# A graph kernel on one core: 100 of the 196 source row gathers move behind the payload gather, and the work on them goes in column parts

## The chip, the core and the metric

The kernel runs on one core of a Trainium2 chip. A core has five engines with programs of their own: TensorE, VectorE (DVE), ScalarE (ACT), GpSimd (POOL) and the sync engine (SP), which here only starts transfers. They meet through semaphores alone. The metric is the device time of one execution, in microseconds (us); lower is better.

## The reference

Four graph layers follow each other on 100000 nodes with 32 features and 25000 edges (`src`, `dst`; `dst` is sorted). Each layer normalizes, clips at zero, passes messages and adds the result to `x`:

```python
h = jnp.maximum(_layernorm(x, axis=-1), 0.0)
x = x + _L0_gnn_ref(h, src, dst)                      # norm * (sum of norm*h over the edges + norm*h)
h = jnp.maximum(_layernorm(x, axis=-1), 0.0)
x = x + _L1_gnn_ref(h, edge_index, L1_gnn_theta)      # 4 steps of a Laplacian polynomial
h = jnp.maximum(_layernorm(x, axis=-1), 0.0)
x = x + _L2_gnn_ref(h, ..., src, dst, edge_type_86)   # typed messages with a gate, summed at dst
h = jnp.maximum(_layernorm(x, axis=-1), 0.0)
x = x + _L3_gnn_ref(h, src, dst)                      # 10 damped steps
```

In the first of them only nodes that are a source collect messages:

```python
deg = jax.ops.segment_sum(jnp.ones(edge_row.shape[0], dtype=x.dtype), edge_row, num_segments=n)
norm = jax.lax.rsqrt(1.0 + deg)[:, None]
xs = norm * x
agg = jax.ops.segment_sum(xs[edge_col], edge_row, num_segments=n)
return norm * (agg + xs)
```

## The kernel before

Nodes without an edge only need the norms; they are computed for all nodes in dense turns that stream `x` through SBUF. Everything else is done per edge. The 25000 edges lie in 128 partitions with 196 columns each (`EC`), so that a table of rows is 128 x (196 x 32) numbers, 6272 per partition. One indirect DMA of GpSimd fetches the rows of one column, 128 rows, so a gather of all edges is 196 instructions.

The start, engine by engine, in the order of each engine's program:

- VectorE sorts the source keys (first sort), merges them with the destination keys, computes from this where each edge's node ends are, and sends these words through DRAM (lines 600 to 805). It then takes the norm of the destination rows `XD`, writes the payload table `X2T` (line 831, semaphore `pay_ready`), takes the next norm of `XD`, and makes the second sort (`sort_rows` at line 857, semaphore `back_ready`), which gives the way back from the source order. After the reloaded words it starts the first dense turn (line 928), prepares the segments, clears the list area (`l1_zero`), and takes the norm of the source rows `XS` (line 1069), for which it waits for all 196 source gathers.
- Then it waits for the payload, compacts the edges that have to be fetched in later steps into lists (`compact_edges`, a long chain of small instructions with `MAX8` and `MATCH_REPLACE8`), and forms the segment sums (`segment_sums`: 32 scans, a carry through TensorE, and two full-width operations). Lines 1075 to 1078 form the first layer's sum in `XS`, lines 1080 to 1085 write the own table `OWNT` (semaphore `l1_own_ready`), and line 1086 starts the second layer's norm.
- GpSimd gathers the destination rows, waits for `srows_idx` and gathers the source rows (`XS`, line 463), waits for `pay_stored` and `pay_free` and gathers the payload (`PAY`, line 466), waits for `l1_zero` and `l1_own_stored`, and gathers 64 columns of the own table and 64 of the first table (lines 469 and 471), and so on through the layers.
- The sync engine's queue runs in the order of its program: the word transfers, then line 373 (waits for `back_ready`), line 375 (waits for that store), line 377 (waits for `pay_ready`, stores the payload table), then `listed_tables("l1")` with the own table at line 381 and the first table at line 383.
- ScalarE takes the square roots of all norms: each `root(n)` in its program serves n of them in turn.

Nearly every VectorE instruction is chained: `link` makes it raise a semaphore and the next one wait for it. `link.many` does so once for a group.

Of the kernel before, what the change touches and what calls it, by code (L numbers as in the profile page):

```python
# [6 lines left out]
N = 100000  # L7
# [37 lines left out]
assert P * DROWS + TAIL_P * TAIL_C == N  # L45
L2_PARTS = ((0, 100), (100, EC))
L2_TURNS = ((0, 24), (24, EC // 4))
UNROLL = 4
# [4 lines left out]
def build(nc, x, src, dst, etype, theta, w_basis, w_comp, w_self, a1t, a1b, a2t, a2b, rel, out):  # L53
# [29 lines left out]
    with ctx:  # L83
# [117 lines left out]
        def dense_temps(wide, narrow):  # L201
# [73 lines left out]
            src_in dst_in et_in keys_d_in low_ready sorted_ready sorted_stored half_in sorted_in words_ready words_stored words_x_in words_in back_ready back_stored back_in  # L275
            union_in union_out xdst_in srows_idx xsrc_in pay_ready pay_stored pay_free payload_in
            root_in root_out
# [45 lines left out]
        def _(sp):  # L323
# [54 lines left out]

            def listed_tables(lay):
                sp.wait_ge(s[lay + "_own_ready"], 1)  # L380
                sp.dma_start(tables[lay, "own"].rearrange("(p c) w -> p (c w)", p=P), ownt_f).then_inc(s[lay + "_own_stored"], 16)
                sp.wait_ge(s[lay + "_first_ready"], 1)
                sp.dma_start(tables[lay, "first"].rearrange("(p c) w -> p (c w)", p=P), first_f).then_inc(s[lay + "_first_stored"], 16)
# [9 lines left out]

            listed_tables("l1")
            sp.wait_ge(s["s2_ready"], 1)
# [11 lines left out]

            listed_tables("l3")
            sp.wait_ge(s["fits_set"], 1)
# [10 lines left out]
        def _(pool):  # L420
            def gather(dest, table, idx, bound, sm, n=EC, first=0):

                for k in range(first, first + n):
                    G.indirect_dma_start(out=dest(k), out_offset=None, in_=table,  # L424
                                         in_offset=bass.IndirectOffsetOnAxis(ap=idx[:, k:k + 1], axis=0),
                                         bounds_check=bound, oob_is_err=False).then_inc(sm, 16)
# [35 lines left out]
            pool.wait_ge(s["srows_idx"], 1)  # L462
            gather(lambda k: XS[:, k, :], x, icols["srcS"], N - 1, s["xsrc_in"])
            pool.wait_ge(s["pay_stored"], 16)
            pool.wait_ge(s["pay_free"], 1)
            gather(lambda k: PAY[:, k, :], pay_dram, icols["edgeS"], P * EC - 1, s["payload_in"])
            pool.wait_ge(s["l1_zero"], 1)
            pool.wait_ge(s["l1_own_stored"], 16)
            gather(lambda k: OWN1[:, k, :], tables["l1", "own"], owni, P * EC - 1, s["l1_own_in"], GW1)
# [79 lines left out]
        def _(dve):  # L549
# [517 lines left out]
            V.memset(kept[:, 0:kept_w], 0.0).then_inc(s["l1_zero"], 1)  # L1067
            dve.wait_ge(s["xsrc_in"], 16 * EC)
            layernorm(XS, M, OUT)

# [3 lines left out]
            segment_sums(link, PAY[:, :, 0:D], s["carry_in"], s["carry_out"], 1, OUT)  # L1074
            link(tt(OUT, M, bc(col("nsrc")), ALU.mult))
            link(tt(Z, Z, OUT, ALU.add))
            link(tt(Z, Z, bc(col("nsrc")), ALU.mult))
            link(tt(XS, XS, Z, ALU.add))

            link(V.tensor_copy(OWNT[:, :, 0:D], XS))  # L1080
            link(V.tensor_copy(OWNT[:, :, D], col("l3S")))
            link(V.tensor_copy(OWNT[:, :, D + 1], col("dis")))
            link(V.tensor_copy(OWNT[:, :, D + 2], col("src_out")))
            link(V.tensor_copy(OWNT[:, :, D + 4], col("linear")))
            V.tensor_copy(OWNT[:, :, D + 3], col("kn")).then_inc(s["l1_own_ready"], 1)
            layernorm(XS, OUT, Z)
# [21 lines left out]

            dve.wait_ge(s["l1_own_stored"], 16)
            dve.wait_ge(s["l1_own_in"], 16 * GW1)  # L1110
# [308 lines left out]
        def _(act):  # L1419
# [61 lines left out]
            dense_turns(0, EARLY, EARLY_IN)  # L1481
            root(1)

# [165 lines left out]
```

## Time and profile before

| | before |
|---|---|
| median of 3 runs | 4112.67 us (4108.81 to 4113.3) |
| the profiled execution | 4101.0 us |
| its span, first to last instruction | 4099.2 us |
| GpSimd busy | 2518.1 us (61%), 2240 instructions |
| VectorE busy | 1938.2 us (47%), 3685 instructions |
| TensorE busy | 384.9 us (9%) |
| ScalarE busy | 281.0 us (7%) |
| source gathers, 196 on GpSimd | 251.9 us busy, mean 1285 ns |
| payload gathers, 196 on GpSimd | 230.9 us busy, mean 1178 ns |

No engine is busy throughout; what counts is the chain of work that ended last, which the profile follows back from the last instruction. The table's busy shares only say where to look. The times of a row are those of the one profiled execution, counted from its first instruction. An instruction that waits for a semaphore isn't counted as busy; the profile shows its idle time and what ended it.

### The profile page before, as it was taken

What the parts mean: (1) busy time and instruction counts of PE and PEld (TensorE: products, weight loads), DVE (VectorE), ACT (ScalarE), POOL (GpSimd) and SP (SyncE); (2) the same over time, 40 slices, a digit from 0 to 9 for tenths busy, and PEclk for the clock granted to TensorE, in tenths of its full rate; (3) what the DMA queues carried; (4) which work ended last, traced back from release to release, by engine and by line L of the source; (5) the groups of instructions that cost most, each with busy time, mean ns of one, the idle gap of its engine ahead of it and who ended that gap; (6) DMA issues with size and microseconds to landing.
All of it is one profiled execution on the core that took longest, in us unless ns stands there. A gap on an engine that the chain in (4) does not pass through costs nothing.

```text
span 4099.2 us, 15693 instructions
## 1 busy us (share of the span) xinstructions
PE 384.9 (9%) x1643; PEld 140.5 (3%) x1643; DVE 1938.2 (47%) x3685; ACT 281.0 (7%) x1132; POOL 2518.1 (61%) x2240
## 2 busy tenths in 40 slices
PE   0000000000000000000010000374770000000000
PEld 0000000000000000000000000121220000000000
DVE  4139956923952303999860000378779330010010
ACT  0000000100000000111100000132330000000000
POOL 7747873874385577888787777200002847777776
DMA  1000001100110121222000000000001100211221
GB/s 17 12 11 11 18 11 65 36 11 8 67 44 6 30 13 31 61 61 59 28 3 5 5 7 6 3 0 0 0 0 38 40 15 22 12 16 12 12 15 6
DMA packets 82826, 83.83 MB, mean 20 GB/s; under 512 B 47244, under 2 KB 74648, under 8 KB 81480
## 3 DMA queue, kind: packets, MB, share of 16 engines
q0 software_dynamic: 70912, 26.24, 7.5%
q1 hardware_dynamic: 5992, 31.44, 1.9%
q10 hardware_dynamic: 5856, 25.60, 1.7%
q14 instruction: 65, 0.53, 0.0%
q8 instruction: 1, 0.02, 0.0%
HBM read 40.72 MB, written 53.51 MB: 23 GB/s over the span
## 4 chain that ended last, share of the span: by engine, by line
issue 38%; DVE 30%; POOL 13%; another core or an unknown queue 11%; PE 4%; ACT 1%; DMA 1%; DVEq 0%; POOLq 0%; ACTq 0%
POOL out L430 7%; POOL z L424 5%; DVE mf L553 4%; DVE z L553 3%; DVE outs L553 2%; DVE xs L886 2%; DVE pay L902 2%; DVE xs L891 2%; DVE z L1275 1%; DVE st L578 1%; DVE st L574 1%; PE ps L1606 1%; POOL mf L424 1%; DVE pay L553 1%
## 5 line engine op out<-in xcount | busy, mean ns | idle before, releaser
L424 POOL DMA_INDIRECT mf<-l_own_rows,lists x124 | 199.3, 1607 | 694.8 <-DMA l_own_rows<-pay 657.6
L1060 DVE TENSOR_TENSOR_SCAN z<-nsrc,z 128x24 f32<-128x24 f32 x320 | 38.6, 202 | 641.7 <-DMA z<-l_third_rows,nsrc 625.4
L424 POOL DMA_INDIRECT xs<-in_x,i_src x196 | 251.9, 1285 | 106.6 <-issue 62.3
L424 POOL DMA_INDIRECT pay<-payload_by_dst,i_rank x196 | 230.9, 1178 | 122.5 <-issue 62.4
L424 POOL DMA_INDIRECT z<-l_third_rows,nsrc x240 | 239.6, 998 | 86.9 <-issue 73.7
L424 POOL DMA_INDIRECT mf<-x_rows,i_srcX x196 | 250.7, 1279 | 66.9 <-issue 66.9
L1287 DVE CUSTOM_DVE_ANT_0 pay<-pay 128x32 f32<-128x32 f32 x196 | 36.8, 188 | 537.8 <-issue 426.3
L553 DVE TENSOR_TENSOR mf<-mf 128x128 f32<-128x128 f32 (+5 forms) x575 | 171.9, 337 | 210.0 <-remote 145.3
L424 POOL DMA_INDIRECT xd<-x_rows,i_dstX x196 | 233.1, 1189 | 59.7 <-issue 59.7
L430 POOL DMA_INDIRECT out<-outs,i_outS x196 | 200.3, 1022 | 65.5 <-issue 65.5
L424 POOL DMA_INDIRECT xd<-in_x,i_dst x196 | 196.5, 1002 | 65.7 <-issue 65.7
L430 POOL DMA_INDIRECT out<-outs,i_outD x196 | 196.2, 1001 | 59.7 <-issue 59.7
L1275 DVE TENSOR_REDUCE z<-pay 128x512 f32 x196 | 192.4, 1002 | 0.0
L424 POOL DMA_INDIRECT mf<-l_first_rows,lists x124 | 133.5, 1077 | 37.8 <-issue 37.8
L553 DVE TENSOR_TENSOR pay<-ps,pay 128x512 f32<-128x512 f32 x196 | 134.1, 684 | 0.0
L1606 PE MATMUL ps<-pay 64*128 64x512 f16 x196 | 118.6, 605 | 92.4 <-issue 54.7
L1607 PE MATMUL ps<-pay 64*128 64x512 f16 x196 | 123.6, 631 | 0.0
L1596 PE MATMUL ps<-ident,pay 128*86 128x128 f16 x197 | 64.8, 329 | 572.3 <-issue 322.7
L424 POOL DMA_INDIRECT mf<-l_second_rows,nsrc x48 | 54.4, 1134 | 99.3 <-DMA l_second_rows<-mf 85.3
L1426 ACT ACTIVATE sq_out<-sq_in 128x196 f32<-128x196 f32 x16 | 5.9, 366 | 1444.3 <-DVE sq_in L564 1013.0
L430 POOL DMA_INDIRECT out<-mf,lists x60 | 79.5, 1325 | 18.3 <-issue 18.3
L1554 PE MATMUL ps<-ident,small 128*128 128x128 f32 x4 | 1.6, 501 | 900.1 <-DVE small L939 900.1
(417 smaller groups left out, 2592.0 us busy)
## 6 DMA issues: line engine op xcount, KB each, us to landing
z<-in_x ACTq DMA_DIRECT2D x20, 624.0 KB
out<-z ACTq DMA_DIRECT2D x20, 624.0 KB
l_own_rows<-pay SPq DMA_DIRECT2D x2, 3626.0 KB, 10.0
l_first_rows<-mf SPq DMA_DIRECT2D x2, 3234.0 KB, 9.3
l_third_rows<-z SPq DMA_DIRECT2D x10, 384.0 KB
z<-l_third_rows,nsrc POOLq DMA_INDIRECT x240
payload_by_dst<-z SPq DMA_DIRECT2D x1, 3234.0 KB, 9.3
x_rows<-z SPq DMA_DIRECT2D x1, 3234.0 KB
```

Of the source, the lines that this page charges most:

```text
L424: G.indirect_dma_start(out=dest(k), out_offset=None, in_=table, in_offset=bass.IndirectOffsetOnAxis(ap=idx[:, k:k + 1], axis=0), bounds_ch ...
L430: G.indirect_dma_start(out=table, out_offset=bass.IndirectOffsetOnAxis(ap=idx[:, k:k + 1], axis=0), in_=source(k), in_offset=None, bounds_ ...
L553: return V.tensor_tensor(o, a, b, op)
L574: chain(V.tensor_reduce(m, xin, AX.X, ALU.add))
L578: chain(V.tensor_reduce(v, hout, AX.X, ALU.add))
L886: chain(V.tensor_reduce(dst1[b][0:pn, 0:cn], X3, AX.X, ALU.add))
L891: chain(V.tensor_reduce(dst2[b][0:pn, 0:cn], rows(dsq[b][0:pn, 0:w]), AX.X, ALU.add))
L902: chain(V.scalar_tensor_tensor(out=rows(dxc[b][0:pn, 0:w]), in0=rows(dxc[b][0:pn, 0:w]), scalar=0.0, in1=bc(dst1[b][0:pn, 0:cn]), op0=ALU. ...
L1275: V.tensor_reduce(Z[:, bass.ds(t, 1), :], prod[slot].rearrange("p (b o) -> p o b", o=D), AX.X, ALU.add).then_inc(s["l2_done"], 1)
L1596: T.transpose(OTp[b % 2], oh[b], ident16[:])
L1606: T.matmul(PWm[b % 2], xyt[b][0:2 * D, :], w_high, start=True, stop=False)
L1607: T.matmul(PWm[b % 2], xyt[b][0:2 * D, :], w_low, start=False, stop=True)
```

## The change

The source rows are handled in three column parts (96, 80 and 20 columns), the own table in two (176 and 20). GpSimd issues the 96 gathers of the first part where all 196 stood, then the payload gather, and then the other 100. VectorE takes the norm of the first part where that of all stood; after the segment sums it writes the five narrow columns of the own table, takes the norm of the second part, forms the sum and the wide columns of the first 176, takes the norm of the third part, and forms the rest. `layernorm` is the same function with fewer columns. The sync queue stores the own table in two transfers, and GpSimd waits for both. ScalarE serves two more roots.

```diff
+XS_PARTS = ((0, 96), (96, 176), (176, EC))
+OWN_PARTS = ((0, 176), (176, EC))
...
-            def listed_tables(lay):
-                sp.wait_ge(s[lay + "_own_ready"], 1)
-                sp.dma_start(tables[lay, "own"].rearrange("(p c) w -> p (c w)", p=P), ownt_f).then_inc(s[lay + "_own_stored"], 16)
+            def listed_tables(lay, parts):
+                for k, (lo, hi) in enumerate(parts):
+                    sp.wait_ge(s[lay + "_own_ready"], k + 1)
+                    sp.dma_start(tables[lay, "own"].rearrange("(p c) w -> p c w", p=P)[:, lo:hi, :],
+                                 OWNT[:, lo:hi, :]).then_inc(s[lay + "_own_stored"], 16)
...
-            listed_tables("l1")
+            listed_tables("l1", OWN_PARTS)
...
-            listed_tables("l3")
+            listed_tables("l3", ((0, EC),))
...
-            gather(lambda k: XS[:, k, :], x, icols["srcS"], N - 1, s["xsrc_in"])
+
+            def source_rows(part):
+                lo, hi = XS_PARTS[part]
+                gather(lambda k: XS[:, k, :], x, icols["srcS"], N - 1, s[f"xsrc_in{part}"], hi - lo, lo)
+
+            source_rows(0)
             pool.wait_ge(s["pay_stored"], 16)
             pool.wait_ge(s["pay_free"], 1)
             gather(lambda k: PAY[:, k, :], pay_dram, icols["edgeS"], P * EC - 1, s["payload_in"])
+            source_rows(1)
+            source_rows(2)
             pool.wait_ge(s["l1_zero"], 1)
-            pool.wait_ge(s["l1_own_stored"], 16)
+            pool.wait_ge(s["l1_own_stored"], 16 * len(OWN_PARTS))
...
-            dve.wait_ge(s["xsrc_in"], 16 * EC)
-            layernorm(XS, M, OUT)
+
+            def source_norm(part):
+                lo, hi = XS_PARTS[part]
+                dve.wait_ge(s[f"xsrc_in{part}"], 16 * (hi - lo))
+                layernorm(XS[:, lo:hi, :], M[:, lo:hi, :], OUT[:, lo:hi, :], w=hi - lo)
+
+            source_norm(0)
...
-            link(tt(OUT, M, bc(col("nsrc")), ALU.mult))
-            link(tt(Z, Z, OUT, ALU.add))
-            link(tt(Z, Z, bc(col("nsrc")), ALU.mult))
-            link(tt(XS, XS, Z, ALU.add))
-
-            link(V.tensor_copy(OWNT[:, :, 0:D], XS))
             link(V.tensor_copy(OWNT[:, :, D], col("l3S")))
             link(V.tensor_copy(OWNT[:, :, D + 1], col("dis")))
             link(V.tensor_copy(OWNT[:, :, D + 2], col("src_out")))
             link(V.tensor_copy(OWNT[:, :, D + 4], col("linear")))
-            V.tensor_copy(OWNT[:, :, D + 3], col("kn")).then_inc(s["l1_own_ready"], 1)
+            link(V.tensor_copy(OWNT[:, :, D + 3], col("kn")))
+
+            def first_layer(lo, hi):
+                xs, z, o, norm = XS[:, lo:hi, :], Z[:, lo:hi, :], OUT[:, lo:hi, :], bc(col("nsrc")[:, lo:hi], D)
+                link(tt(o, M[:, lo:hi, :], norm, ALU.mult))
+                link(tt(z, z, o, ALU.add))
+                link(tt(z, z, norm, ALU.mult))
+                link(tt(xs, xs, z, ALU.add))
+                V.tensor_copy(OWNT[:, lo:hi, 0:D], xs).then_inc(s["l1_own_ready"], 1)
+
+            source_norm(1)
+            first_layer(*OWN_PARTS[0])
+            source_norm(2)
+            first_layer(*OWN_PARTS[1])
             layernorm(XS, OUT, Z)
...
-            root(1)
+            root(3)
```

## Rows read from the trace of the kernel before

**Rows 1.** The chain that ended last, in order of time: start, us, what.

```profile
850.82 130.23 issue
...
1014.92 14.76 DVE z L946 x32
...
1175.03 43.35 issue
```

**Rows 2.** GpSimd's timeline: start, us, instruction, idle before it and its releaser.

```profile
311.92 0.99 POOL L424 DMA_INDIRECT xs<-in_x,i_src  x1 [44.33 <-DVE i_src L708]
...
444.04 6.93 POOL L424 DMA_INDIRECT xs<-in_x,i_src  x1 [0.30 <-issue]
...
625.13 0.99 POOL L424 DMA_INDIRECT xs<-in_x,i_src  x1 [0.30 <-issue]
...
686.23 0.99 POOL L424 DMA_INDIRECT pay<-payload_by_dst,i_rank  x1 [60.12 <-DMA payload_by_dst<-z]
...
978.54 1.00 POOL L424 DMA_INDIRECT pay<-payload_by_dst,i_rank  x1 [0.30 <-issue]
```

**Rows 3.** The sync queue's timeline.

```profile
674.09 0.32 SPq L373 DMA_DIRECT2D source_ends<-mf  x1
...
676.15 0.43 SPq L377 DMA_DIRECT2D payload_by_dst<-z  x1
1076.26 0.32 SPq L381 DMA_DIRECT2D l_own_rows<-pay  x1
```

**Rows 4.** VectorE's timeline in the second sort.

```profile
551.99 4.19 DVE L553 TENSOR_TENSOR mf<-mf 128x128 f32<-128x128 f32 x16
...
599.04 0.50 DVE L553 TENSOR_TENSOR mf<-mf 128x128 f32<-128x128 f32 x2 [2.30 <-remote]
```

**Rows 5.** Busy time by stretch: stretch, length, busy (instructions) per engine, PEclk, DMA share, GB/s.

```profile
556.18:633.33 77.15, 0.00 (x0) 0.00 (x0) 18.42 (x68) 0.00 (x0) 53.79 (x54) 1.00 0.08 12
633.33:673.76 40.43, 0.00 (x0) 0.00 (x0) 37.67 (x136) 0.00 (x0) 0.00 (x0) 1.00 0.00 0
120.00:180.00 60.00, 0.00 (x0) 0.00 (x0) 12.04 (x44) 0.00 (x0) 43.79 (x44) 1.00 0.08 12
981.00:1015.00 34.00, 2.65 (x7) 1.68 (x7) 27.73 (x108) 0.00 (x0) 0.00 (x0) 1.00 0.00 0
1015.00:1045.00 30.00, 0.63 (x2) 0.50 (x2) 29.17 (x36) 0.00 (x0) 0.00 (x0) 1.00 0.00 0
...
2052.20:2077.70 25.50, 0.59 (x2) 0.50 (x2) 5.33 (x20) 0.00 (x0) 19.51 (x20) 1.00 0.04 3
```

**Rows 6.** VectorE's timeline, wide operations on 196 and on 100 columns.

```profile
821.44 6.69 DVE L553 TENSOR_TENSOR outs<-xs,st 128x6272 f32<-128x6272 f32 x1
...
1044.07 6.69 DVE L553 TENSOR_TENSOR outs<-mf,nsrc 128x6272 f32<-128x6272 f32 x1
...
2081.51 3.49 DVE L553 TENSOR_TENSOR z<-mf,st 128x3200 f32<-128x3200 f32 x1
```

**Rows 7.** GpSimd's timeline at the first and the last of these.

```profile
821.65 7.36 POOL L424 DMA_INDIRECT pay<-payload_by_dst,i_rank  x1 [0.30 <-issue]
...
2081.71 4.16 POOL L424 DMA_INDIRECT xd<-x_rows,i_dstX  x1 [0.30 <-issue]
```

**Rows 8.** VectorE's timeline: small instructions beside a long run of transfers.

```profile
1468.02 2.66 DVE L1060 TENSOR_TENSOR_SCAN z<-nsrc,z 128x24 f32<-128x24 f32 x23 [39.33 <-DMA z<-l_third_rows,nsrc]
...
1483.58 0.18 DVE L1061 COPY lists<-z 128x32 f32<-128x32 f32 x1 [6.11 <-remote]
...
2053.24 0.16 DVE L553 TENSOR_TENSOR small<-small,kp 128x1 f32<-128x1 f32 x1 [1.05 <-DVE small L1023]
```

**Rows 9.** GpSimd's timeline, the last gather that released VectorE at 1468.02.

```profile
1461.67 1.00 POOL L424 DMA_INDIRECT z<-l_third_rows,nsrc  x1 [0.30 <-issue]
```

**Rows 10.** GpSimd's timeline, the first own gather.

```profile
1087.05 3.60 POOL L424 DMA_INDIRECT mf<-l_own_rows,lists  x1 [107.51 <-DMA l_own_rows<-pay]
```

**Rows 11.** The head of the page.

```profile
span 4099.2 us, 15693 instructions
```

More of the change, by code:

```diff
@@ L275, in build @@
             src_in dst_in et_in keys_d_in low_ready sorted_ready sorted_stored half_in sorted_in words_ready words_stored words_x_in words_in back_ready back_stored back_in
-            union_in union_out xdst_in srows_idx xsrc_in pay_ready pay_stored pay_free payload_in
+            union_in union_out xdst_in srows_idx xsrc_in0 xsrc_in1 xsrc_in2 pay_ready pay_stored pay_free payload_in
             root_in root_out
@@ L1107, in _ @@
                                                 op0=ALU.mult, op1=ALU.add))
-            dve.wait_ge(s["l1_own_stored"], 16)
+            dve.wait_ge(s["l1_own_stored"], 16 * len(OWN_PARTS))
             dve.wait_ge(s["l1_own_in"], 16 * GW1)
```

## The prediction

> **What bounds the kernel now.** I read the chain that ended last first, then the queues around its largest step. The chain (in order of time) has one long hole before the first layer: from 850.8 to 981.0 us VectorE has nothing to do and waits for the last of the 196 payload gathers [rows 1]. So the question is what sets the end of that gather. GpSimd's own timeline answers it: the source gathers run from 311.9, the payload gather starts only at 686.2 after 60.1 us of idling, and its last instruction ends at 979.5 [rows 2]. What it idled for is on the sync queue: that queue stores the payload table at 676.2, right behind the two transfers that belong to the second sort (674.1), because line 377 stands behind lines 373 and 375 in its program [rows 3]. Hence the source gathers do not hold back the payload gather by occupying GpSimd. The second sort on VectorE does, by ending late.
>
> The sort ends late because of the source gathers, though. Until 556 its compare instructions run at 4.19 us for 16; at 599 the same pair of instructions is preceded by 2.30 us of waiting [rows 4]. The busy table by stretch makes it plain: from 556.2 to 633.3 VectorE finishes 68 instructions in 77.2 us beside 54 gathers, and from 633.3 to 673.8, with GpSimd idle, 136 in 40.4 us. The first sort shows the same state: 44 instructions and 44 gathers in 60 us [rows 5]. I call it lockstep: about one small VectorE instruction for each gather.
>
> After the payload the chain runs through VectorE without a break up to the own table, whose store starts at 1076.3 [rows 3], then through 64 own gathers on GpSimd.
>
> **Part 1, the gathers leave the sort: a gain.** With 96 source gathers left in front, GpSimd is done with them at 451.0 (the 96th starts at 444.0 and takes 6.93) [rows 2], a hundred us ahead of the lockstep. The 68 instructions then go at the clean rate, 40.43/136 = 0.297 us each, 20.2 us in place of 77.2: 57.0 us saved [rows 5]. The store, the payload gather and the early dense turn move up together, so what they do to each other stays. Payload gather starts at 629.2. Bounds: 50 (some lockstep remains) to 59.
>
> **Part 2, the first norm is narrower: a gain.** The norm of the source rows runs beside the payload gather. A 196-column VectorE operation of 6.69 us [rows 6] holds a gather for 7.36 us instead of 1.0 [rows 7]; three of the norm's five wide operations do so, 17.3 us in all. For 96 columns an operation takes 3.36 us: between 6.69 us for 196 columns and 3.50 us for 100 (3200 elements) [rows 6] lie 0.0333 us per column and a constant of 0.16. A 3.49 us operation held a gather 4.16 us [rows 7], so three hold it some 7.5 us in sum: 9.8 us saved. Bounds 5 to 12. The payload gather ends at 979.5 - 57.0 - 9.8 = 912.7. Its landing is a new matter: with GpSimd stopped, VectorE went on 1.5 us after the last gather; with further transfers behind it, a gather issued at 1461.7 released VectorE at 1468.0, 5.3 us after its end [rows 2, 8, 9]. Here 100 gathers follow, so VectorE starts at 918, not 914.
>
> The Trainium skill bears on this price. Its page "SBUF — State Buffer", section "Who interferes with whom", says that VectorE and GpSimd share one port pair under an exclusive lock, but infers that tensor_tensor takes only the read side, while writing descriptors needs the write side, so that it should not stall such DMAs. By that, part 2 would save nothing. The 7.36 us gather speaks against it, and I go by the row.
>
> **Part 3, 100 gathers beside the compaction: the large unknown.** Behind the payload GpSimd issues 80 and 20 gathers at once. VectorE meanwhile has the list compaction and the segment sums, 142 instructions up to the first full-width operation and 63 us when GpSimd is silent (981.0 to 1044.1) [rows 5, 6]. The nearest rows are two. The second compaction, beside gathers, ran cleanly at first and fell into lockstep near 2053; from there on it did 20 instructions in 25.5 us beside 20 gathers [rows 5, 8]. And where VectorE came out of an idle time beside a long unbroken run of transfers, 23 scans went cleanly and the rest did not; the copy behind them then waited 6.11 us [rows 8]. The state here is the second one: VectorE has idled some 140 us beside gathers. So I take 23 clean instructions (7 us, to 925), then 1.32 us each, the mean of 1.275 and 1.364 [rows 5]. The 100 gathers end at 913 + 132 = 1045; VectorE has then done 23 + 91 = 114. Behind the source gathers the lockstep lasted 7 us more (626.1 to 633.3, [rows 2, 5]), about 10 instructions; the last 18 scans take 14.76/32 = 0.46 us each [rows 1], 8.3 us. With 0.9 for the carry, two full-width operations (13.5) and the five narrow table copies that now stand here (5 x 0.36 = 1.8), VectorE reaches the norm of part 1 at 1076.5. Both parts have landed by then.
>
> **Part 4, what of the norm and sum is now on the path.** Before, from 1044.1 to 1076.1, four full-width operations, a copy and five narrow ones. Now, in order: norm of 80 columns, 5 x 2.82 + 2.0 = 16.1; sum of 176 columns, 4 x 6.02 + 3.1 = 27.3 (0.1 for the gaps); norm of 20 columns, 5 x 0.83 + 1.4 = 5.5; its sum, 3.9. Together 52.8, from 1076.5 to 1129.3. That is 53.2 later than 1076.1. The extra ScalarE roots (two) have an idle engine.
>
> **Part 5, the own table in two stores.** The sync queue waits twice; behind it stand only the first table and the x2 table, which come later anyway. The first 176 columns are on their way since 1120, so GpSimd is released some 3.3 us after the last part instead of the 11.0 us between 1076.1 and 1087.1 [rows 10], and puts two or three own gathers ahead of the next blocking operation: 3.3 us back. VectorE then waits 43 us for own gathers as before [rows 1], so GpSimd carries this difference to the end, and all that follows shifts as a block.
>
> **The sum.** 53.2 - 3.3 = 50 us later. The profiled execution took 4101.0 us with a span of 4099.2 [rows 11]; it would become 4151. The median shown is 4112.67, 11.7 above it; the prediction for the median is 4112.7 + 50 = 4163. Between a lockstep rate of 1.2 and 1.4 us this case gives 4148 to 4176.
>
> **Rivals.** (B) The lockstep sets in late, as in the second compaction, say after 95 of the 142 instructions; the delay of the last 45 (30 to 45 us) is hidden, because VectorE would wait for part 1 anyhow. Then GpSimd decides: 80 gathers at 1.30 us (104) and 11.5 us under the two full-width operations end at 1028.4, land at 1033.7; norm and sum go to 1077; part 2, held up by these same operations, lands near 1086; its norm and sum end at 1095.4: 19.3 - 3.3 = 16 us later, 4129. For it speaks that in [rows 8] the clean time was long; against it, that VectorE was busy before that. The same page and section of the Trainium skill support B: an operation with at most one SBUF input outside the two-port modes does not contend, and the loser of the lock waits for one instruction only. By this rule the maxima and matches of the compaction would run clean and the time would be B's; the sort's 2.30 us waits beside gathers of 1.0 us do not agree with it.
>
> (C) Faster. Place: the stretch 913 to 1034 on GpSimd. Neither the landing (3.8) nor the two full-width operations (11.5) cost what I charge, and no lockstep delays VectorE beyond part 1. Part 1 lands at 1018.5, the own table is complete at 1071.3, and with the 3.3 and a clean start of the sort (1) the end comes 9 us sooner: 4104, 0.2% faster. It decides only if both charges are nearly nought; the rows of a blocked gather speak against it [rows 7]. A larger gain needs 80 gathers in less than 70 us, which the rhythm of 1.30 excludes.
>
> (D) The change doesn't do what it says: the sort stays slow for another reason than the source gathers. Then part 1 is lost, 57 us: about 4180 to 4220. Against it stands the clean rate as soon as GpSimd stops [rows 5].
>
> **Chances.** The case forecast 0.51, B 0.25, C 0.12, about equal (B with only one of C's two relieved) 0.09, D 0.03. Faster by over 0.2% 0.12, within 0.2% 0.09, slower by over 0.2% 0.79; 0.2%, some 8 us, is about what a measurement of this kernel can tell from no change. The range takes in B, the equal case and the upper end of the lockstep case: 4107 to 4178.
>
> **What would show it.** Part 1: last sort instruction near 617, payload store near 619, payload gather from 629. Part 2: its last gather near 912. Part 3: compaction instructions 1.2 to 1.4 us apart from about 925, first full-width sum near 1061; in B, near 966 to 1010, with an idle wait for the source rows up to 1034. Part 4: own table complete at 1129 (B: 1095). I am wrong if the compaction runs clean beside the gathers, or if the payload gather does not start 57 us sooner.

## The result, and the profile after

The changed kernel takes 4155.7 us (median of 7 runs, 4152.4 to 4172.0), the kernel before, on the same chips, 4110.8 us (8 runs, 4103.5 to 4116.2). The medians differ by 45 us. The ratio, which compares the means of these runs, is 1.0117, its 95% interval 1.0103 to 1.0132: some 48 us slower. The profiled execution took 4151.3 us with a span of 4149.6, 50.4 more than [rows 11].

First the sync queue of the kernel after (start, duration, queue, line, operation, out<-in), to be read against [rows 3]:

```profile
618.04 0.43 SPq L379 DMA_DIRECT2D payload_by_dst<-z  x1
1121.68 9.79 SPq L384 DMA_DIRECT2D l_own_rows<-pay  x2
```

The payload table is stored 58.1 us earlier (676.15 before). The own table is later: the row joins both of its stores, of which the second goes out only when its columns are complete, at 1131.2 (1076.3 before, one store). Between the payload's store and the own table's lies the loss.

GpSimd's timeline after, against [rows 2]: the last source gather of part 0, the first and last payload gather, the first of the late gathers, and the first own gather (in brackets the idle time before it and who ended it).

```profile
443.68 7.51 POOL L428 DMA_INDIRECT xs<-in_x,i_src  x1 [0.30 <-issue]
628.11 0.99 POOL L428 DMA_INDIRECT pay<-payload_by_dst,i_rank  x1 [176.91 <-DMA payload_by_dst<-z]
909.58 1.00 POOL L428 DMA_INDIRECT pay<-payload_by_dst,i_rank  x1 [0.30 <-issue]
910.88 0.99 POOL L428 DMA_INDIRECT xs<-in_x,i_src  x1 [0.30 <-issue]
1134.29 0.99 POOL L428 DMA_INDIRECT mf<-l_own_rows,lists  x1 [93.10 <-DMA l_own_rows<-pay]
```

GpSimd idles 176.9 us ahead of the payload gather, 60.1 before. The 100 late gathers follow at once and are through at 1041.2.

VectorE's timeline after:

```profile
912.20 0.34 DVE L1088 CAST i_rank<-pay 128x196 int32<-128x196 f32 x1 [136.80 <-DMA pay<-payload_by_dst,i_rank]
...
918.18 0.35 DVE L993 MATCH_REPLACE8 st<-st 128x200 f32<-128x200 f32 x1
919.89 0.37 DVE L992 MAX8 st<-st 128x8 f32<-128x200 f32 x1 [1.36 <-issue]
921.29 0.09 DVE L993 MATCH_VALUE_LOAD st<-st 128x8 f32 x1 [1.03 <-DVE st L992]
921.37 0.35 DVE L993 MATCH_REPLACE8 st<-st 128x200 f32<-128x200 f32 x1
924.09 0.37 DVE L992 MAX8 st<-st 128x8 f32<-128x200 f32 x1 [2.37 <-remote]
...
938.09 0.20 DVE L567 TENSOR_SCALAR sq_out<-sq_out 128x64 f32<-128x64 f32 x1 [1.21 <-DVE sq_out L567]
939.50 0.20 DVE L567 TENSOR_SCALAR sq_out<-sq_out 128x64 f32<-128x64 f32 x1 [1.22 <-DVE sq_out L567]
...
1062.96 6.69 DVE L564 TENSOR_TENSOR outs<-ps,head 128x6272 f32<-128x6272 f32 x1 [0.73 <-PE ps L1581]
...
1078.25 2.82 DVE L585 TENSOR_REDUCE st<-xs 128x80 f32<-128x2560 f32 x1
...
1131.04 6.68 DVE L585 TENSOR_REDUCE st<-xs 128x196 f32<-128x6272 f32 x1
```

VectorE starts 68.9 us earlier than before (981.1). Its first 20 instructions run cleanly, the last of them at 918.2; then MAX8, value load and replace, a group that took 0.87 us, come every 4.2 us, and single instructions every 1.40 us. Each still takes its own time (MAX8 0.37 us); the delay stands ahead of it. The next table gives this by stretch (length, then busy time and number of instructions of TensorE, its weight load, VectorE, ScalarE and GpSimd, the clock, the transfers' share and GB/s):

```profile
556.18:613.00 56.82, 0.00 (x0) 0.00 (x0) 52.92 (x193) 0.00 (x0) 0.00 (x0) 1.00 0.00 0
920.00:1041.00 121.00, 2.65 (x7) 1.68 (x7) 22.19 (x87) 0.00 (x0) 92.82 (x93) 1.00 0.09 13
```

In the second sort, with no gather beside it, 193 instructions in 56.8 us (0.29 each); in the compaction 87 in 121 us (1.39 each) beside 93 gathers.

The own table balances the account. I take it as complete where the instruction behind its last copy starts: at 1131.04 in place of 1076.08. The sort gives back 58.1 us. The payload gather with its narrower norm gives 10.8 (from the payload store to VectorE's start 294.2, before 305.0). From VectorE's start to the first full-width sum it now takes 150.8 us, before 49.5 (981.11 to 1030.61): 101.3 lost. From there to the complete own table 68.1, before 45.5: 22.6 lost. -58.1 - 10.8 + 101.3 + 22.6 = +55.0. The own gathers have landed at 1269.5 in place of 1218.5, +51.0, and the span ends +50.4. So close an agreement at the end is partly chance: from the complete own table to the end the traces of this document took between 3018.6 us (this one) and 3046.2 (the one with 36 gathers paced), before 3023.1. Further down, therefore, the time of the own table is what separates two orders, not a single span. (The kernel with paced scatters changes what comes behind and stands outside of this.)

### The profile page after: what moved, and what is told of

Read it like the earlier page. It is cut to its first block, busy times and chain, and to the rows that moved or that the text cites. A ratio compares the mean times of both kernels' runs of the same rounds, so it can differ in the third digit from the quotient of the medians.

```text
span 4149.6 us, 15720 instructions
## 1 busy us (share of the span) xinstructions
PE 384.4 (9%) x1643; PEld 140.5 (3%) x1643; DVE 1941.8 (47%) x3708; ACT 281.7 (7%) x1134; POOL 2466.4 (59%) x2240
## 4 chain that ended last, share of the span: by engine, by line
DVE 33%; issue 26%; POOL 18%; another core or an unknown queue 14%; PE 5%; ACT 1%; DMA 1%; POOLq 0%; DVEq 0%; ACTq 0%
POOL out L434 7%; POOL mf L428 7%; DVE mf L564 5%; POOL z L428 5%; DVE z L564 3%; DVE pay L913 2%; DVE xs L897 2%; DVE xs L902 1%; PE ps L1629 1%; DVE outs L564 1%; DVE z L1298 1%; PE ps L1630 1%; DVE st L589 1%; DVE st L585 1%
## 5 line engine op out<-in xcount | busy, mean ns | idle before, releaser
L428 POOL DMA_INDIRECT pay<-payload_by_dst,i_rank x196 | 220.1, 1123 | 239.3 <-DMA payload_by_dst<-z 176.9
L428 POOL DMA_INDIRECT xs<-in_x,i_src x196 | 210.5, 1074 | 104.4 <-issue 59.4
L1449 ACT ACTIVATE sq_out<-sq_in 128x196 f32<-128x196 f32 x18 | 6.6, 366 | 1513.6 <-DVE sq_in L575 1513.6
L1465 ACT ACTIVATE pay<-pay 128x1248 f32<-128x1248 f32 x48 | 59.6, 1242 | 308.1 <-DVE pay L564 219.0
```

The source lines that it names most:

```text
L1465: S.activation(dsq[b][0:pn, 0:w], dxc[b][0:pn, 0:w], ACT.Square).then_inc(s["dense_sq"], 1)
```

## Experiments

**What each part costs.** Three kernels take the change apart. The column parts alone, all 196 source gathers ahead of the payload gather again:

```diff
             source_rows(0)
+            source_rows(1)
+            source_rows(2)
             pool.wait_ge(s["pay_stored"], 16)
...
-            source_rows(1)
-            source_rows(2)
```

> The column parts alone: all 196 source gathers stand ahead of the payload gather as before, norm and sum are cut as in the change. My theory: the second sort stays slow (payload store at 676), VectorE starts at 970.3 (10.8 us earlier, from the narrower norm), 49.5 us clean, 13.4 us of segment sums, 1.8 of narrow copies and 52.8 of norm and sum: own table complete at 1088, 12 us later than before, less 3.3: +8.6 us, 4119 (4113 to 4126). Rival (the parts cost nothing, all of the loss is the gathers'): 4100.

The change without the 100 late gathers:

```diff
-            source_rows(1)
-            source_rows(2)
...
-                dve.wait_ge(s[f"xsrc_in{part}"], 16 * (hi - lo))
+                if part == 0:
+                    dve.wait_ge(s[f"xsrc_in{part}"], 16 * (hi - lo))
```

> The changed kernel without the 100 late gathers (columns 96 to 195 of the source rows are never fetched, so their norm and what follows from it is computed from what lies in the buffer); everything else stays. My theory: VectorE starts at 912.2, first full-width sum at 961.7 (49.5 us, as 981.1 to 1030.6 before), own table complete near 1030; against the kernel before that is 46 us and 3.3 us from the two stores: 49.6 us less, 4061 (4054 to 4068). Rival (the column parts and the second sort, not the gathers, make the loss): the time stays above 4110.

The change with the late gathers held until the compaction is through:

```diff
+            pool.wait_ge(s["compacted"], 1)
             source_rows(1)
             source_rows(2)
...
             compact_edges(PAY[:, :, D], col("send"), wt)
+            V.memset(small[:, 1:2], 0.0).then_inc(s["compacted"], 1)
```

> The changed kernel, but GpSimd starts the 100 late gathers only when the list compaction is through. My theory (small VectorE instructions go one per gather while GpSimd issues an unbroken run of indirect gathers): the compaction runs clean, from 912.2 to 946 (33.8 us, as 981.1 to 1014.9 before) instead of to 1042; the gathers run from 946, the 80 of part 1 land near 1065, VectorE waits idle for them, and part 2 lands near 1115, so the own table is complete near 1124 in place of 1131 and the time is about 4149 (4142 to 4158). Rival (the compaction is slow in the changed kernel for a reason of its own, for instance after the narrower norm): it still takes some 125 us, the gathers begin only near 1040, and the time is above 4220.

Measured against the kernel before on the same chip (its median there 4118.6 us, 19 runs): parts alone 4123.7 us, ratio 1.0003 (0.9980 to 1.0025); without the late gathers 4073.7, 0.9864 (0.9823 to 0.9904); held back 4172.7, 1.0122 (1.0062 to 1.0183). The first lies in the range that was expected; the other two lie above theirs (4054 to 4068, 4142 to 4158). The intervals are wide, so the traces carry the reading. VectorE's start, the first full-width sum and the complete own table (the row behind its last copy), first with the parts alone:

```profile
973.87 0.34 DVE L1088 CAST i_rank<-pay 128x196 int32<-128x196 f32 x1 [136.88 <-DMA pay<-payload_by_dst,i_rank]
...
1023.78 6.69 DVE L564 TENSOR_TENSOR outs<-ps,head 128x6272 f32<-128x6272 f32 x1 [0.73 <-PE ps L1581]
...
1091.86 6.68 DVE L585 TENSOR_REDUCE st<-xs 128x196 f32<-128x6272 f32 x1
```

without the late gathers:

```profile
939.05 0.34 DVE L1087 CAST i_rank<-pay 128x196 int32<-128x196 f32 x1 [136.75 <-DMA pay<-payload_by_dst,i_rank]
...
988.84 6.69 DVE L562 TENSOR_TENSOR outs<-ps,head 128x6272 f32<-128x6272 f32 x1 [0.72 <-PE ps L1580]
...
1056.93 6.68 DVE L583 TENSOR_REDUCE st<-xs 128x196 f32<-128x6272 f32 x1
```

and with the gathers held back:

```profile
915.76 0.34 DVE L1089 CAST i_rank<-pay 128x196 int32<-128x196 f32 x1 [136.62 <-DMA pay<-payload_by_dst,i_rank]
...
965.53 6.69 DVE L565 TENSOR_TENSOR outs<-ps,head 128x6272 f32<-128x6272 f32 x1 [0.73 <-issue]
...
1061.93 2.82 DVE L586 TENSOR_REDUCE st<-xs 128x80 f32<-128x2560 f32 x1 [81.08 <-DMA xs<-in_x,i_src]
...
1116.24 0.82 DVE L586 TENSOR_REDUCE st<-xs 128x20 f32<-128x640 f32 x1 [10.75 <-DMA xs<-in_x,i_src]
...
1125.71 6.68 DVE L586 TENSOR_REDUCE st<-xs 128x196 f32<-128x6272 f32 x1
```

In all three the first full-width sum comes 49.8 to 49.9 us after the start: without gathers beside it the compaction is as quick as before. The late gathers are what slows it. From start to own table it is 118.0 us with the parts alone and 117.9 without the late gathers, 23 more than the 95.0 before, less 10.8 that the narrow norm gives ahead of the start: the column parts cost 12 us at the own table, as expected. (With the parts alone the own table stands 15.8 us later, 3.7 of them because the payload was stored that much later in this execution.)

In the profile without the late gathers all stands 26.8 us later from the payload store on, 644.9 against 618.0, though the edit does not touch this stretch. It is the lockstep again, this time beside the last of the 96 early gathers. First this profile, where it has set in, then the kernel after, whose VectorE is through with the same work at 422:

```profile
410.00:440.00 30.00, 0.00 (x0) 0.00 (x0) 11.70 (x25) 0.00 (x0) 23.13 (x23) 1.00 0.08 13
```

```profile
400.00:420.00 20.00, 0.00 (x0) 0.00 (x0) 19.08 (x41) 0.00 (x0) 15.73 (x15) 1.00 0.08 12
```

The words that VectorE prepares here leave at 449.4 in place of 421.9. So the lockstep can set in during one execution where it does not in another.

Held back, the gathers leave the compaction clean, but VectorE then idles 81.1 and 10.8 us for them, and the own table is complete 5 us earlier than in the change. So 100 gathers behind the payload cost 101 us (218.8 less 117.9), and holding them back gives only 9 us of it back (1125.71 - 915.76 = 210.0 from start to own table): GpSimd's time for them, 130 us in the change, stands between payload and own table. This run doesn't divide the 101 us, since it makes GpSimd wait 36.5 us for the compaction; the run with 36 paced gathers below does.

**What the lockstep hangs on.** Four kernels, all with the order of the kernel before. At most two gathers outstanding, destination and source:

```diff
                 for k in range(first, first + n):
+                    if ring:
+                        sm = s[ring[k % len(ring)]]
+                        if k >= len(ring):
+                            pool.wait_ge(sm, 16 * (k // len(ring)))
```

> The kernel before, but of the destination and of the source gathers at most two are outstanding: each waits on one of two semaphores, taken in turn, for the landing of the gather two before it. Theory (a): lockstep comes from transfers piling up in GpSimd's queue; with two outstanding it is gone, the first sort needs about 1/3 of its time beside the gathers, and the time falls by 60 us or more. Theory (b): it comes from GpSimd's writing of each gather's descriptors holding VectorE's port, whatever the queue's depth; then one instruction per gather stays, and the time is the same or up to 20 us longer (the gathers' interval grows from 1.30 to about 1.4).

The same with three semaphores, `ring` of length 3:

> As the kernel with two outstanding gathers (destination and source gathers of the kernel before), but with three semaphores in turn, so that a gather waits for the landing of the one three before it. A gather lands about 1.5 us after its 1.0 us on GpSimd, so at 1.30 us apart the third before it has already landed: hardly any wait, interval 1.30 to 1.35. Theory (a), GpSimd's gathers leave VectorE room only if there are gaps between them: with the interval back near 1.30 the lockstep is back, the payload store stands near 676 and the time near that of the kernel before. Theory (b), the wait instruction itself breaks the run, however short it is: VectorE does some 190 instructions from 60 to 120 us as with two outstanding, the payload store stands near 517 or earlier, and GpSimd ends its three gathers some 60 us sooner than with two outstanding.

One outstanding:

```diff
+                    if depth and k - first >= depth:
+                        pool.wait_ge(sm, 16 * (k - first - depth + 1))
```

> The kernel before, but each destination and each source gather waits for the landing of the one before it, so they go 2.6 us apart. Theory (a), gaps: no lockstep, VectorE does some 190 instructions or more from 60 to 120 us and the payload store stands near 500; GpSimd then sets the end, with 392 x 2.6 = 1020 us before the payload gather: some 4450 us. Rival, one instruction per gather whatever their distance: VectorE does 23 instructions in that minute and the first sort takes twice as long as before.

And two tiny fills ahead of each gather, no wait for a landing:

```diff
+            def beat():
+                if beats[0]:
+                    pool.wait_ge(s["beat"], beats[0])
+                G.memset(idle[:, 3:4], 0.0).then_inc(s["beat"], 1)
+                beats[0] += 1
...
+                    if beating:
+                        beat()
+                        beat()
```

> The kernel before, but ahead of each destination and source gather GpSimd does two small fills of one column of its own, in sequence, and waits for no landing. The gathers' interval grows from 1.30 to some 1.5 to 1.7. Theory (a), gaps: no lockstep, as with two outstanding gathers (payload store before 530). Rival, what matters is that a gather's transfers have landed before the next is issued: lockstep as before, now at the longer interval, 60/1.6 = 38 VectorE instructions from 60 to 120 us, payload store after 700.

The first sort is the cleanest place to read them. The stretch from 60 to 120 us, columns as above (with the fills GpSimd's 93 instructions are 31 gathers and 62 fills). The kernel before:

```profile
60.00:120.00 60.00, 0.00 (x0) 0.00 (x0) 11.28 (x42) 0.00 (x0) 46.11 (x46) 1.00 0.09 13
```

two outstanding, then three, then one, then the tiny fills:

```profile
60.00:120.00 60.00, 0.00 (x0) 0.00 (x0) 55.83 (x192) 0.00 (x0) 38.01 (x38) 1.00 0.09 16
```

```profile
60.00:120.00 60.00, 0.00 (x0) 0.00 (x0) 12.10 (x45) 0.00 (x0) 45.99 (x47) 1.00 0.10 13
```

```profile
60.00:120.00 60.00, 0.00 (x0) 0.00 (x0) 55.81 (x193) 0.00 (x0) 18.91 (x19) 1.00 0.06 11
```

```profile
60.00:120.00 60.00, 0.00 (x0) 0.00 (x0) 55.86 (x192) 0.00 (x0) 38.57 (x93) 1.00 0.09 15
```

The interval of the destination gathers is, first to last start over 195: two outstanding (332.25 - 8.70)/195 = 1.66 us; three (267.07 - 8.70)/195 = 1.32; one (643.76 - 8.70)/195 = 3.26; tiny fills (395.21 - 8.86)/195 = 1.98; before (266.60 - 8.70)/195 = 1.32. Where it is 1.32, VectorE does about one instruction per gather, wait instructions or not; where it is 1.66 or more, VectorE runs free, and whether the pause comes from a landing or from a fill makes no difference. So a semaphore wait alone does nothing, one instruction per gather is no rule for gathers further apart, and no gather has to wait for a landing: pauses of GpSimd between gathers are enough. What a pause changes isn't separated here: gathers further apart are also fewer in flight at a time. Some sizes were missed. One outstanding makes the interval 3.26, not 2.6, stores the payload table at 827.8, not near 500, and takes 4739 us, not 4450. The fills make it 1.98, not 1.5 to 1.7, and the payload table is stored at 579.7, not before 530. In both the norm of the destination rows waits for the last destination gather.

The rhythm of 1.3 us alone doesn't make the lockstep either. Before it sets in, VectorE runs at full rate beside the same unbroken gathers, here in the second sort of the kernel before:

```profile
530.00:556.00 26.00, 0.00 (x0) 0.00 (x0) 24.20 (x89) 0.00 (x0) 19.90 (x21) 1.00 0.08 13
```

It is 89 instructions beside 21 gathers, and only from 556 on 68 beside 54 [rows 5]. What starts it wasn't found.

The gain in the sorts is large. With two outstanding the payload table is stored here:

```profile
517.30 0.43 SPq L377 DMA_DIRECT2D payload_by_dst<-z  x1
...
1089.28 0.32 SPq L381 DMA_DIRECT2D l_own_rows<-pay  x1
```

159 us earlier than in [rows 3]; yet the own table is 13 us later and the ratio of the times 1.0029 (1.0007 to 1.0051), where 60 us less or better was expected. The source gathers, now 1.66 and more us apart, end at 713.7, and the payload gather queues behind them: the bound has moved from VectorE to GpSimd. One outstanding took 4739.4 us, the fills 4240.8, three outstanding 4094.8 (one execution each, before 4111.8): with more pause GpSimd ends later.

**Pauses only where VectorE needs them.** The order of the change, paced (at most two outstanding) for the first 100 destination gathers, source columns 64 to 95, and the 80 of part 1:

```diff
+                    if pair:
+                        one = s[sm[(k - first) % 2]]
+                        if k in paced and k - first >= 2:
+                            pool.wait_ge(one, 16 * ((k - first) // 2))
```

> The changed kernel, with the gathers paced (at most two outstanding, by two semaphores in turn) only where VectorE runs small instructions: the first 100 destination gathers (beside the first sort), columns 64 to 95 of the source gathers (second sort) and the 80 of part 1 (compaction). My theory: the first sort ends near 235 and the second near 480, the payload gather runs from about 485 to 780, the compaction clean to about 850, part 1 lands near 920, own table complete near 975 (1131 in the changed kernel), time about 4000 (3970 to 4040), and the order of the change is then a gain over the kernel before. Rival: what is won in the sorts is lost again on GpSimd, as with two outstanding everywhere: 4110 or more.

The order of the kernel before, without column parts, paced for the first 100 destination gathers and source columns 64 to 109:

> The kernel before, in its own order and without column parts, paced as the order of the change was in the run before this one: at most two gathers outstanding for the first 100 destination gathers and for columns 64 to 109 of the source gathers. My theory: the sorts are as quick as there, payload table stored near 500, but the payload gather waits for all 196 source gathers, starts near 635 and ends near 917; own table complete near 1013, time about 4050 (4035 to 4065). Against 4021 for the order of the change under the same pacing this makes that order a gain of some 25 us once the sorts are quick. Rival: the order never matters once the sorts are quick, 4021.

The change with only 36 late gathers paced:

> The changed kernel, with only the first 36 of the late gathers paced (at most two outstanding), so that only the lockstep in the compaction is taken away. My theory: VectorE runs clean from 912 to the first full-width sum at 962, then waits for part 1, whose last gather ends near 1041 (36 at 1.66, 44 at 1.30, 12 us under the two full-width sums); norm and sum to 1085, part 2 near 1093, own table complete near 1100 in place of 1131: 4125 (4115 to 4135). So at most two thirds of the change's 45 us are the lockstep's; what is left is the wait for part 1. Rival: the loss is all lockstep: 4110 or less.

Measured: 4020.9 us, ratio 0.9780 (0.9747 to 0.9813) for the order of the change; 4061.8, 0.9876 (0.9846 to 0.9906) for the order before; 4132.4, 1.0035 (1.0020 to 1.0050) with pacing behind the payload only. The own table, in this order, is complete at 994.2, 1026.4 and 1097.7; near 975, 1013 and 1100 were expected. In the first, the compaction was not clean: from VectorE's start to the first full-width sum it took 83.1 us (794.40 to 877.52), in place of 49.5. Once the sorts are quick, GpSimd with its 588 gathers is the bound, and the change that was a loss is a gain of 32 us at the own table, some 40 us (0.96% of the time, from two chips; with both intervals about 0.5 to 1.4%).

In the last of the three, VectorE (first fence) and GpSimd (second) show the same:

```profile
910.89 0.35 DVE L1098 CAST i_rank<-pay 128x196 int32<-128x196 f32 x1 [137.10 <-DMA pay<-payload_by_dst,i_rank]
...
919.79 0.37 DVE L1001 MAX8 st<-st 128x8 f32<-128x200 f32 x1 [2.37 <-remote]
...
961.02 0.37 DVE L1001 MAX8 st<-st 128x8 f32<-128x200 f32 x1
961.43 0.09 DVE L1002 MATCH_VALUE_LOAD st<-st 128x8 f32 x1
...
993.18 6.69 DVE L572 TENSOR_TENSOR outs<-ps,head 128x6272 f32<-128x6272 f32 x1 [0.72 <-PE ps L1591]
...
1033.81 2.82 DVE L593 TENSOR_REDUCE st<-xs 128x80 f32<-128x2560 f32 x1 [25.30 <-DMA xs<-in_x,i_src]
```

```profile
910.87 1.00 POOL L436 DMA_INDIRECT xs<-in_x,i_src  x1 [0.30 <-issue]
912.82 1.00 POOL L436 DMA_INDIRECT xs<-in_x,i_src  x1 [0.95 <-DMA xs<-in_x,i_src]
914.12 1.00 POOL L436 DMA_INDIRECT xs<-in_x,i_src  x1 [0.30 <-issue]
```

The gathers are paced from 911, alternately 1.30 and some 1.9 us apart, and still VectorE goes into lockstep at 917, again after 20 clean instructions and at the same 1.40 us per instruction as in the change, until some 40 us later it runs free. It stays free when the pacing ends at 969. The first full-width sum is at 993, not at the 962 expected; the wait for part 1 covers that, so the time came out as expected for another reason in part. Two corrections follow: the 1.40 us is not the gathers' own rhythm (here 26 of them take 41.7 us, 1.60 each), and behind a long unbroken run (here the payload gather) pauses end the lockstep only after a while. That the payload gather prepared it is my reading; pacing its end as well was not tried.

**Moving the split, and the second layer.** 110/70/16 columns in place of 96/80/20, and of part 1 only 36 gathers paced in place of 80 (of part 0 columns 64 to 99):

```diff
-XS_PARTS = ((0, 96), (96, 176), (176, EC))
+XS_PARTS = ((0, 110), (110, 180), (180, EC))
```

> The order of the change with pacing in the sorts and the compaction, and the split moved from 96/80/20 to 110/70/16 columns, because GpSimd idled 18.5 us ahead of the payload gather; of part 1 only the first 36 gathers are paced. My theory: the payload gather keeps its end near 792, part 1 lands near 908 in place of 930, the own table is complete near 968 in place of 993: 25 us less than with the first split, 3996 (3985 to 4010). Rival: VectorE's wait for part 1 (37.4 us there) is set by something else than the number of gathers: no change, 4021.

and with it the last destination gathers and the 284 output scatters of the second layer paced:

```diff
+                    if isinstance(sm, tuple):
+                        name = sm[k % 2]
+                        if sent.get(name):
+                            pool.wait_ge(s[name], 16 * sent[name])
```

> As the run with 110/70/16 columns, and in addition at most two outstanding for the second part of the second layer's destination gathers (96) and for the 284 scatters of output rows behind them, beside which the second layer's loop ran at 22.5 us per turn (2146 to 2608 in the kernel before) and at 2.9 us per turn once they had ended. Theory: the same lockstep, now through VectorE's small steps in each turn; with gaps the 22 slow turns take 64 us in place of 483, GpSimd's scatters end 100 to 150 us later, still ahead of the third layer's own gathers, and the time falls by about 400 us, to 3600 (3550 to 3680). Rival: the loop's turns are slow for another reason than GpSimd's unbroken run (the transfers themselves, or ScalarE and TensorE waiting on each other): no gain, 3996 or up to 100 us more.

The split with the shorter pacing gives 4003.7 us, 0.9733 (0.9702 to 0.9764), the own table at 970.2, 24 us earlier; which of the two edits gave how much isn't divided. Pacing in the second layer gives 3653.3 us, **0.8885** (0.8855 to 0.8916): faster than both kernels, by 11 and 12%. The second layer's loop takes one of the 196 edge columns after the other through TensorE, ScalarE and VectorE (four in each turn of the program), and VectorE's row operation stands once in each. Its first, 24th and last use in the kernel before:

```profile
2131.34 0.19 DVE L1287 CUSTOM_DVE_ANT_0 pay<-pay 128x32 f32<-128x32 f32 x1 [2.19 <-issue]
...
2579.57 0.19 DVE L1287 CUSTOM_DVE_ANT_0 pay<-pay 128x32 f32<-128x32 f32 x1 [20.50 <-issue]
...
3081.04 0.19 DVE L1287 CUSTOM_DVE_ANT_0 pay<-pay 128x32 f32<-128x32 f32 x1 [0.60 <-ACT pay L1522]
```

and with the pacing, the same three:

```profile
2019.72 0.19 DVE L1335 CUSTOM_DVE_ANT_0 pay<-pay 128x32 f32<-128x32 f32 x1 [2.19 <-issue]
...
2073.85 0.19 DVE L1335 CUSTOM_DVE_ANT_0 pay<-pay 128x32 f32<-128x32 f32 x1 [0.61 <-issue]
...
2621.39 0.19 DVE L1335 CUSTOM_DVE_ANT_0 pay<-pay 128x32 f32<-128x32 f32 x1 [0.61 <-ACT pay L1571]
```

The 24th column comes 54 us after the first in place of 448; the loop takes 602 us in place of 950. (The expectation's turns are these columns.) The 50 us that are missing to the expected 400 lie behind the 24th column: 548 us to the last, in place of 501, for a part of these columns now runs beside scatters. Two of them on GpSimd:

```profile
2446.40 0.98 POOL L452 DMA_INDIRECT out<-outs,i_outS  x1 [0.62 <-issue]
2447.68 0.98 POOL L452 DMA_INDIRECT out<-outs,i_outS  x1 [0.30 <-issue]
```

A gap of 0.62 in place of 0.30 us ahead of every second scatter, 1.47 us from one to the next on average, is nearly enough: beside these scatters a column takes 3.0 to 3.1 us, beside the paced gathers (1.58 us apart) 2.4, as with GpSimd silent. One slow column of the kernel before, beside unbroken gathers, shows that the lockstep's count isn't kept here:

```profile
2198.78:2221.17 22.39, 1.96 (x8) 0.62 (x8) 1.89 (x5) 0.90 (x5) 16.93 (x18) 1.00 0.04 3
```

VectorE does 5 instructions beside 18 gathers, TensorE 8, ScalarE 5. The longest hole lies between TensorE and ScalarE: the last matmul starts at 2207.0, ScalarE's copy of its result at 2220.8.

## Why the prediction was right, and where it was not

**What bounds.** That the late end of the second sort, not GpSimd's time, set the payload gather holds: with the gathers gone the sort runs at 0.29 us per instruction and GpSimd idles 176.9 us.

**Part 1** (57.0 us): measured 58.1.

**Part 2** (9.8 us): measured 10.8 in the change, 10.9 with the parts alone (973.87 - 679.80 = 294.1 against 305.0). Nearly right; the three narrow operations held their gathers 6.1 us, not 7.5 (gathers of 3.05, 3.08 and 2.96 us in place of 1.0). By the inference that the Trainium skill draws in "SBUF — State Buffer", section "Who interferes with whom", that tensor_tensor does not stall descriptor writing, it would have been nothing; the trace disagrees again, for instance with the gather of 7.51 us at 443.68 beside a TENSOR_TENSOR of 6.69 us at 443.63.

**Landing** (5.3 us, VectorE at 918): mis-sized. The last payload gather ended at 910.6, VectorE went on at 912.2, 1.6 us later, as without gathers behind it. At the place that the row was taken from, the kernel after shows 5.1 us again (gather ended at 1513.6, VectorE on at 1518.7). Scatters stand behind that gather, and VectorE's work there was itself slow [rows 8, 9]; which of these makes its landing longer isn't shown.

**Part 3**: lockstep after 23 clean instructions (measured 20; the last starts 6.0 us after the first, 7 predicted), then 1.32 us each: mis-sized, 1.39 by the table, 1.40 by the rows. Over some 90 instructions this is 7 us. By luck it made good what the start was early (912.2 in place of 918: 3.7 us of landing, 2.1 of parts 1 and 2): first full-width sum at 1063.0, predicted near 1061. One phrase was also loose: the 63 us of GpSimd's silence contain the two segment sums; up to the first of them it is 49.5. Rival B, late lockstep, did not come to pass, and neither did the clean compaction that the prediction drew for it from the Trainium skill's rule in the same section of "SBUF — State Buffer", that an operation with at most one SBUF input outside the two-port modes does not contend: MAX8 reads one tensor, and it and the value load behind it start 1.40 us apart. Its own 0.37 us is as before, and the delay lies between the instructions, so whether the port has a part in it isn't shown. But B's arithmetic is borne out where the lockstep was kept off the path: it gave +16 us, and the run with 36 paced gathers measured +14 (0.35%, interval 0.20 to 0.50).

**Part 4** (52.8 us): from 1078.25 to 1131.04, 52.8. **Part 5** (3.3): the first own gather starts 3.25 us after the own table is complete, before 11.0 after; 55.0 at the own table became 51.0 at the landing. **Sum**: +50 predicted, +50.4 in span, with the two sizes of part 3 cancelling as said. The median was predicted at 4163, within 4107 to 4178, and came to 4155.7: its distance to the kernel before is 45 us, and the 4112.7 that it was counted from was 4110.8 in the later runs. One sum of the prediction does not come out: between 1.2 and 1.4 us, 101 instructions move the time by 12 us down and 8 up, 4151 to 4171, not 4148 to 4176.

**What the prediction did not see.** It priced the lockstep as a fact of gathers beside small instructions. The runs show that a pause of some 0.3 us per gather ends or prevents it, and that two larger stretches (the first sort, the second layer's loop) suffer from such a stall. It also called the lockstep the large unknown of part 3. By the runs it is less than half of what the late gathers cost: with 36 of them paced, start to own table is 1097.73 - 910.89 = 186.8 us, 32 less than the 218.8 of the change. The pacing itself took GpSimd 12 us more (36 gathers in 59.4 us; at 1.30 us each they take 46.8), so without this price the lockstep's share is some 44 of the 101 us, an estimate from these rows; the rest is GpSimd's time for the gathers.

## What to carry to other kernels

Where GpSimd issues an unbroken run of indirect transfers, compare the pace of the other engines' small instructions beside it with their pace when it is silent; in the sorts one for one was the warning, in the loop holes between the engines. A second semaphore with a wait for the transfer before last is a cheap test. Put the pauses only where another engine is the bound, since 1.66 us in place of 1.32 cost GpSimd a fifth of its rate. A move of work on a queue is best judged again once such a stall is gone: the same change cost 48 us with slow sorts and gave some 40 with quick ones.

## What the runs showed of the hardware

- Gathers 1.32 us apart can hold small VectorE instructions to one per 1.3 to 1.4 us (42 in 60 us); 1.66 us apart they leave them their full rate (192 in 60 us). At 1.3 us it isn't so from the first gather on (89 instructions in 26 us from 530 to 556), and in one execution it set in where in another it did not. The reason for the edge was not found.
- In the lockstep the pace is 1.40 us per instruction even beside gathers that average 1.60 us, a value load and the replace behind it still go 0.08 us apart, and the two instructions of a `link.many` pair in the sort still run together (0.49 us for both), but the instruction behind them starts 2.80 us after the pair did, twice 1.40 (593.44, 596.25 and 599.04 in the kernel before). After a long unbroken run paced gathers needed some 40 us to end it. Where VectorE had idled beside such a run, it did 18 to 20 instructions cleanly first, in all five traces with gathers right behind the payload.
- The second layer's loop, with TensorE and ScalarE in it, went from 19.5 us per column (448/23) to 2.4 us, and its longest hole, 13.8 us from the last matmul's start to ScalarE's copy, has no VectorE work in it. So the stall is not VectorE's memory access alone; whether it sits in the handovers between engines or in what feeds them with instructions stays open.
- Beside the payload gather of the kernel before, three VectorE operations with two inputs (6.69 us each, at 821.44, 828.17 and 844.12) each held one gather, for 7.36, 6.42 and 6.56 us in place of 1.0; the reduction of the same width at 834.89 held none.
